# An attention kernel's softmax bookkeeping: unequal patterns for the shift, a pairwise maximum for the guard, and one half moved into the value copies

### Which function is being tuned?

```python
xn = layernorm(x)                                  # x is 4 x 1024 x 256
# 16 heads of 128; 256 compressed entries (4 rows each)
sc = where(causal, q @ ck.T * scale, NEG)
tv, ti = top_k(sc, 8)
sel = tv > NEG / 2
e = exp(tv - max(tv)) * sel
pw = e / maximum(e.sum(), 1e-09)
ctx_sparse = pw @ cv[ti]
sl = where(band_mask, q @ window(lk).T * scale, NEG)
ctx_local = softmax(sl) @ window(lv)
merged = (ctx_sparse + ctx_local) * 0.5
s = merged @ Wo + bo
out = x + s * silu(W2 @ fwht(silu(W1 @ xn) * (W3 @ xn)))
```

### What was edited?

The shift reads two groups of three elements and writes three groups of two, six elements instead of two; the two that are used lie at columns 0 and 4 of its result. The guard is a maximum over pairs: the sums are written beside a constant 1e-9 that GpSimd stored once. The doubling is gone, and the copies of the value rows and of the compressed value rows scale by 0.5. GpSimd fills `st` and `den` at the start, and VectorE waits for that at its first tile.

```diff
-        st = sb("st", [P, 2, 10], F32)
-        nm = sb("nm", [P, 2, 2], F32)
-        den, rden = sb("den", [P, 2, 2], F32), sb("rden", [P, 4, 2], F32)
+        st = sb("st", [P, 2, 16], F32)
+        nm = sb("nm", [P, 2, 9], F32)
+        den, rden = sb("den", [P, 2, 2, 2], F32), sb("rden", [P, 4, 2], F32)
+        larger = sb("larger", [P, 2, 2], F32)
...
+            pool.memset(st[:, :, :], 0.0).then_inc(small_set, 1)
+            pool.memset(den[:, :, :, :], DEN_MIN).then_inc(small_set, 1)
...
                 act.activation(vf[:, j, :, :].rearrange("p h d -> p (h d)"), bank_of(VAL, n)[:, :],
-                               ACT.Copy).then_inc(v_done, 1)
+                               ACT.Copy, scale=0.5).then_inc(v_done, 1)
...
-                act.activation(prob[:, h, C:W], sloc[:, i, :], EXP, bias=nm[:, i, 1:2],
-                               scale=rq[:, q % QB, h:h + 1], accum_out=den[:, i, 1:2]).then_inc(exp_done, 1)
+                act.activation(prob[:, h, C:W], sloc[:, i, :], EXP, bias=nm[:, i, 4:5],
+                               scale=rq[:, q % QB, h:h + 1], accum_out=den[:, i, 1, 0:1]).then_inc(exp_done, 1)
...
                 act.activation(cvf[:, :, :], X[:, 0:C].rearrange("p (e d) -> p e d", e=ET),
-                               ACT.Copy).then_inc(cv_done, 1)
+                               ACT.Copy, scale=0.5).then_inc(cv_done, 1)
...
+                if m == 0:
+                    dve.wait_ge(small_set, 2)
                 by_itself(dve)
                 dve.max(st[:, i, 0:TOPK], SC[m % 3][:, 0:ns]).then_inc(top8_done, 1)
...
-                dve.tensor_scalar(nm[:, i, :], st[:, i, 0:9:8], 0.1 * NEG, nrq[:, q % QB, h:h + 1], ALU.max,
+                two_threes = st[:, i, :].rearrange("p (a b) -> p a b", a=2)[:, :, 0:3]
+                three_twos = nm[:, i, :].rearrange("p (a b) -> p a b", a=3)[:, :, 0:2]
+                dve.tensor_scalar(three_twos, two_threes, 0.1 * NEG, nrq[:, q % QB, h:h + 1], ALU.max,
                                   ALU.mult).then_inc(max_done, 1)
...
-                                         ALU.is_ge, ALU.mult, accum_out=den[:, i, 0:1]).then_inc(sum_sel, 1)
+                                         ALU.is_ge, ALU.mult, accum_out=den[:, i, 0, 0:1]).then_inc(sum_sel, 1)
...
-                dve.tensor_scalar(den[:, i, :], den[:, i, :], DEN_MIN, 2.0, ALU.max, ALU.mult).then_inc(den_done, 1)
+                dve.tensor_reduce(larger[:, i, :], den[:, i, :, :], AX.X, ALU.max).then_inc(den_done, 1)
...
-                dve.reciprocal(rden[:, m % HG, :], den[:, m % 2, :]).then_inc(sel_done, 1)
+                dve.reciprocal(rden[:, m % HG, :], larger[:, m % 2, :]).then_inc(sel_done, 1)
```

More of the change, by code:

```diff
@@ L294, in program @@
         set_done, tabk_ready, tabq_ready = sem("set_done"), sem("tabk_ready"), sem("tabq_ready")
+        small_set = sem("small_set")
         had_step, had_done = sem("had_step"), sem("had_done")
```

### What does the profiler show before the change?

How to read it: one execution, slowest core, us unless ns; L and a number is a source line. 1 busy time by engine, 2 the same in 40 slices (tenths; PEclk the granted TensorE clock), 3 DMA queues, 4 the chain that set the end, 5 groups by cost and what they waited for, 6 DMA issues and landing times.

```text
span 325.4 us, 6892 instructions; the slowest of 8 cores (320.7 to 325.4 us)
## 1 busy us (share of the span) xinstructions
PE 303.6 (93%) x2142; PEld 245.2 (75%) x2142; DVE 236.4 (73%) x881; ACT 230.8 (71%) x613; POOL 185.7 (57%) x276
## 2 busy tenths in 40 slices
PE   8299978888999999998999999999999999999986
PEld 8297955657788887786788868577878887988774
DVE  0878456879997869786899898958697668465443
ACT  1243737699898979795888778959797668685660
POOL 2227523978865653646679997856665353431230
PEclk9879999999999999999999999999999999999999
DMA  6996251212300110007100201200000000000000
GB/s 155 294 337 202 69 193 65 64 35 65 94 5 3 25 42 0 5 30 237 57 2 1 67 0 34 71 27 3 3 0 1 2 0 2 2 2 16 2 17 32
DMA packets 6563, 18.43 MB, mean 57 GB/s; under 512 B 608, under 2 KB 2784, under 8 KB 6016
## 3 DMA queue, kind: packets, MB, share of 16 engines
q1 hardware_dynamic: 6528, 18.00, 17.6%
HBM read 17.48 MB, written 0.52 MB: 55 GB/s over the span
## 4 chain that ended last, share of the span: by engine, by line
PE 73%; DVE 12%; ACT 9%; issue 3%; DMA 2%; POOL 0%; DVEq 0%; ACTq 0%; POOLq 0%
PE proj L1159 19%; PE context L1246 13%; PE proj L1390 9%; PE score L1159 8%; PE turn L1228 5%; PE proj L1371 4%; PE proj L1360 4%; PE proj L1196 3%; DMA wof<-x 2%; ACT pt L709 2%; DVE ss L856 1%; PE proj L1335 1%; ACT f_th L682 1%; PE score L1293 1%; DVE nm L921 1%
## 5 line engine op out<-in xcount | busy, mean ns | idle before, releaser
L467 POOL TENSOR_TENSOR y<-rot 128x256 f32<-128x256 f32 x36 | 26.3, 731 | 60.1 <-ACT sq L596 59.4
L709 ACT ACTIVATE pt<-turn 128x512 f32<-128x512 f32 (+1 forms) x61 | 33.0, 540 | 24.1 <-PE turn L1228 24.1
L486 POOL TENSOR_SCALAR prob<-prob,rden 128x256 f32<-128x256 f32 x64 | 30.9, 482 | 30.7 <-DVE rden L938 30.6
L459 POOL TENSOR_TENSOR rot<-y,tabc 128x256 f32<-128x256 f32 x36 | 26.4, 732 | 22.9 <-DVE y L851 14.6
L1246 PE MATMUL context<-pt,vf 128*128 128x128 f32 x252 | 38.4, 275 | 0.0
L654 ACT ACTIVATE prob<-sloc,nm,rq 128x256 f32<-128x256 f32 x64 | 38.1, 595 | 0.0
L905 DVE MAX8 st<-score 128x8 f32<-128x224 f32 (+3 forms) x64 | 22.1, 345 | 17.7 <-PE score L1159 17.7
L1228 PE MATMUL turn<-cs,prob 128*128 128x128 f32 x215 | 33.6, 273 | 0.6 <-ACT pt L709 0.5
L1246 PE MATMUL context<-pt,cvf 128*128 128x128 f32 x190 | 32.2, 279 | 1.2 <-ACT pt L709 1.0
L1246 PEld LDWEIGHTS context<-pt,vf 128*128 128x128 f32 x252 | 33.2, 192 | 0.0
L447 POOL TENSOR_TENSOR wcl<-wst,wch 128x512 f16<-128x512 f32 x24 | 27.8, 1164 | 9.0 <-ACT wch L589 9.0
(11 more groups left out here) (172 smaller groups left out, 871.5 us busy)
## 6 DMA issues: line engine op xcount, KB each, us to landing
wst<-wqkv SPq DMA_DIRECT2D x12, 512.0 KB, 3.6
qkb_in<-qkb SPq DMA_DIRECT2D x8, 256.0 KB, 3.4
wof<-wo SPq DMA_DIRECT2D x1, 2048.0 KB, 8.0
stage<-w1t SPq DMA_DIRECT2D x1, 1024.0 KB, 15.9
stage<-w3t SPq DMA_DIRECT2D x1, 1024.0 KB, 19.7
stage<-w2t SPq DMA_DIRECT2D x1, 1024.0 KB, 8.2
wof<-x SPq DMA_DIRECT2D x1, 640.0 KB, 7.6
w2f<-tables SPq DMA_DIRECT2D x1, 528.0 KB, 13.9
```

Of the source, the lines that this page charges most:

```text
L459: pool.tensor_tensor(rot1[:, :, :], of[:, :, 0:ROT], over_heads(tabc[:, tab, :]), ALU.mult).then_inc(rot_parts, 1)
L486: pool.tensor_scalar(prob[:, h, C:W], prob[:, h, C:W], rden[:, h, 1:2], 1.0, ALU.mult, ALU.mult).then_inc(p_ready, 1)
L709: act.activation(pt[:, i, 0:cols], turned_bank(m)[:, 0:cols], ACT.Copy).then_inc(pt_ready, 1)
```

### How long did it take before?

| what | value |
|---|---|
| time, median of 3 runs | 327.34 us (327.0 to 327.73) |
| the profiled execution's own time | 327.36 us |
| span of its slowest core | 325.4 us (cores: 320.7 to 325.4) |
| TensorE matmul busy | 303.6 us (93%) |
| VectorE busy | 236.4 us (73%) |
| ScalarE busy | 230.8 us (71%) |
| GpSimd busy | 185.7 us (57%) |
| TensorE's share of the chain that ended last | 73% (VectorE 12%, ScalarE 9%) |
| TensorE busy from 0 to 80 us | 66.1 us |
| TensorE busy from 80 to 280 us | 196.9 us |

### What was expected?

The prediction took TensorE to bound the kernel, busy 303.6 of 325.4 us. Of about 9 us of its waits in the loop it expected about 3 us back, forecasting 324.2 us, between 321.2 and 326.8 us.

### Faster or slower?

New time over old: 0.9963, so close to no change.

The changed kernel takes 326.3 us, median of 11 runs (325.65 to 326.75), against 327.34 us before. The ratio is 0.9963, 95% interval 0.9951 to 0.9975: about 1 us faster. The forecast was 324.2 us, so the gain is a third of what was forecast; the time lies near the upper end of the stated range, 326.8 us.

A forecast was written before the change was run, and what follows sets the result against it.

The forecast's parts named there:

- VectorE's saving: Shift at about 200 ns and guard reduction at about 180 ns, 64 times each: about 21 us of VectorE's 236.
- The reason for the waits: Surplus time of the 128x2 shift and guard is waiting tied to GpSimd, which reduction and reciprocal do not meet.
- The size of what TensorE gets back: Of about 9 us of TensorE's waits in the loop, a third comes back, about 3 us.
- The list: TensorE's loop waits: 3.5 us on scores, 1.0 on value products, 0.9 on a low half of queries, others about 4.
- Outliers starve TensorE: In the loop, the change takes out the shift and guard outliers that starve TensorE; shift's longest was 2325 ns.
- Slack of VectorE: Most of the about 21 us saved on VectorE was hidden under TensorE.
- The halves and the copies: The halved scale in the value copies changes no duration; GpSimd's two fills come before anybody needs them.

### Why the direction was right and the size wrong

**The main cause of the outcome.** The change made the kernel 1.04 us faster (327.34 to 326.3 us), in the main because one shift of VectorE no longer waits 2.3 us behind one long GpSimd operation. In the kernel before, a butterfly addition of GpSimd (128x1024) ran from 190.92 to 193.27 us, and a 128x2 shift that started at 191.03 us ended at 193.36 us; TensorE then idled 0.69 us for a bank. With that one butterfly cut short and VectorE's program left as it was, the loop from the first to the last tile fell from 255.19 to 254.23 us, and with the whole change it was 253.94 us. With the shift's patterns changed and nothing on GpSimd cut, it was 253.96 us; with equal patterns put back into the changed kernel the shift waited 2.09 us again and the loop took 254.70 us. The other 0.27 us lie six tiles earlier.

**VectorE's saving: right.** The prediction had 21 us less of VectorE's time, by a shift at about 200 and a reduction at about 180 ns. The trace has 20.7 us (236.4 to 215.7), the shift at 200 and the reduction at 152 ns.

**The reason for the waits: right.** The surplus of the old shift and guard was read as waiting tied to GpSimd. The trace shows the shift ending with the butterfly, and with equal patterns over the same six elements the waits are back (longest 2092 ns against 210 ns). The Trainium skill, "VectorE: DVE Perf Modes", section "Mode 2×_2P — use both read ports for one tensor", says that a one-source operation on SBUF can stream its tensor through two read ports at once if the outermost dimension of both patterns is even, or odd and equal. By that rule, two groups read and three groups written shut the mode out, and two read and two written allow it; the traces agree in what waits (longest 210 against 2092 ns), though none shows the mode itself. The Trainium skill, "SBUF — State Buffer", section "Who interferes with whom", says that such an operation and one of GpSimd share a pair of ports, which the first of them holds for its whole instruction while the other is blocked, while a reduction never contends. The trace agrees: 2.33 us beside a butterfly of 2.35 us, and the reductions of the guard lie between 146 and 158 ns in all 64 tiles.

**The size of what TensorE gets back: wrong, and this is the step that failed.** The prediction took about 9 us of TensorE's waits in the loop behind VectorE and ScalarE and expected a third of them, 3 us, without a reason for the third. What came back is 0.9 us of such waits and 1.25 us of loop. The list was too long to begin with: its waits add up to 8.5 us, and one of 0.9 us for a low half of queries (what is left of them after rounding to 16 bits) ends at 53.2 us, before the first shift at 57.0 us. Above all, the list named the engine that released TensorE last, not what that engine had been kept by. The largest group, 3.5 us on the scores behind the masked product, went to 3.3 us. The reason shows at tile 1, in the kernel before and then in the changed one: a shift of 1.09 us became one of 0.21 us, and VectorE waited 0.88 us longer for the next step of a gate, so that nothing after it moved.

```profile
60.55 1.09 DVE L921 TENSOR_SCALAR nm<-st,nrq 128x2 f32<-128x2 f32 x1
...
62.63 0.42 ACT L684 ACTIVATE f_th<-f_th 128x256 f32<-128x256 f32 x1
...
62.95 0.49 ACT L652 ACTIVATE score<-score,nm,rq 128x224 f32<-128x224 f32 x1
...
63.08 0.42 DVE L1045 TENSOR_TENSOR f_a<-f_th,proj 128x256 f32<-128x256 f32 x1 [0.85 <-ACT f_th L684]
```
```profile
60.84 0.21 DVE L929 TENSOR_SCALAR nm<-st,nrq 128x6 f32<-128x6 f32 x1
...
62.93 0.42 ACT L688 ACTIVATE f_th<-f_th 128x256 f32<-128x256 f32 x1
63.25 0.49 ACT L656 ACTIVATE score<-score,nm,rq 128x224 f32<-128x224 f32 x1
...
63.38 0.42 DVE L1053 TENSOR_TENSOR f_a<-f_th,proj 128x256 f32<-128x256 f32 x1 [1.73 <-ACT f_th L688]
```

The times of ScalarE in the two are 0.30 us apart, by the later start of that core's loop. ScalarE takes the exponential of the scores after three steps of a gate, in program order, and these wait for a projection. The shift had been done for over a microsecond. TensorE's wait of 0.90 us at 64.9 us comes after this, and the same gate stands before its longest, 1.65 us at 74.0 us; both have the same length after the change. The one wait of 0.94 us for a low half of queries inside the loop, at 150.7 us, is also unchanged: VectorE works without a pause for 3 us before it, and guard and shift of that step were already short in the kernel before (0.16 and 0.21 us).

**Outliers starve TensorE: right in kind, far too many counted.** In the core read here the kernel before had 20 shifts and guards of over 0.6 us. Three of them cost anything: the shift of 2.33 us, and a guard and a shift that fell into one step. All of the gain lies in two stretches of eight tiles; in the other 47 tiles both kernels keep the same pace to 0.01 us.

**Slack of VectorE.** It is real but not endless. With 22.7 us of evenly spread filler on VectorE on top of the change, the loop lost 0.94 us and the kernel took 327.11 us. The loss is at two waits for low halves of queries, which grew by 0.4 and 0.5 us. At the first, two fillers of about 0.2 us stand in the run of VectorE's work that the wait ends with.

**The halves and the copies: right.** The copies with a scale take 590 ns as before, and neither fill shows on the path.

**The other 0.27 us.** They go away with the new shift alone and with the new guard alone, and the traces show why. In one step of the kernel before, a guard of 0.93 us and a shift of 0.86 us follow each other, and the addition that forms a low half of keys starts at once behind them:

```profile
170.32 0.93 DVE L934 TENSOR_SCALAR den<-den 128x2 f32<-128x2 f32 x1
...
171.51 0.86 DVE L921 TENSOR_SCALAR nm<-st,nrq 128x2 f32<-128x2 f32 x1
172.28 0.68 DVE L874 TENSOR_TENSOR kl<-proj,kh 128x512 f16<-128x512 f32 x1
...
177.31 0.22 PE L1159 MATMUL score<-ckh,qh 128*128 128x96 f16 x1 [0.20 <-DVE prob L928]
```

With the shift changed alone the guard still takes 0.93 us, but VectorE then idles for ScalarE's copy of the keys:

```profile
171.15 0.19 DVE L927 TENSOR_SCALAR nm<-st,nrq 128x6 f32<-128x6 f32 x1
171.61 0.69 DVE L876 TENSOR_TENSOR kl<-proj,kh 128x512 f16<-128x512 f32 x1 [0.26 <-ACT kh L647]
```

From the start of that step's eight-largest operation to the start of this addition it is 2.50 us in the kernel before, and 2.19 us with the shift changed alone, with the guard changed alone (where the shift took 1.16 us) and with the whole change. One long wait per step is hidden behind ScalarE, two are not. With the one butterfly cut short both were still there, and tiles 24 to 32 took 28.56 us as in the kernel before.

**What stays open.** That shorter GpSimd operations hold the guard and the shift in the same way is read from the trace and was not tested apart: the guard of 0.93 us ends at 171.25 us and a GpSimd operation of 1.04 us at 171.23 us, the shift of 0.86 us at 172.37 us and one of 1.16 us at 172.35 us. Why the butterflies come earlier in the loop when only the guard is changed was not followed.

### What carries over to other kernels?

A small operation whose mean is far above its median (here 364 against 209 ns) may be waiting for another engine: put its longest cases on the timeline beside the other engines, and look for the one whose end it shares. Before counting a wait of the bound engine as recoverable, follow it one step further, to what kept the releaser; only the waits where the small operation itself is the last link shrink. Waits that are harmless one by one can still cost when two fall into one step. And a collision is a matter of alignment: make the operation unable to collide, here by unequal patterns or a reduction, since lighter work on the other engine can move the collision to a worse place.

### What did the runs show of the hardware that was not expected?

A 128x6 shift with unequal patterns (200 ns on average) is no slower than the shortest 128x2 shift with equal ones (200 ns). What tells a shift that waits from one that does not is here only the shape of the patterns: the same six elements written as two groups of three had a longest of 2092 ns, written as three groups of two one of 210 ns.

The loop repeats itself closely: in the kernel before, seven of the eight cores needed 255.2 to 255.5 us for it, though their spans ranged from 321.2 to 325.4 us (the eighth needed 256.2 us). What makes a core the slowest lies ahead of the first tile, which these seven reach at 51.9 to 56.0 us. The ratio from 11 runs has an interval of 0.8 us (0.0024 of 327 us); the median of the loop over the cores of one profile came out as 253.94 and 253.96 us for the change and for the shift alone.
